# A fused transformer kernel, second attention: values taken out by ScalarE without their bias, and the second task's rows moved one to two steps sooner

**Profile.** One profiled execution on the slowest core, in us unless ns is written; L12 is line 12 of the kernel. 1 busy time (PEld: TensorE's weight loads), 2 busy tenths in 40 slices (PEclk: granted clock), 3 DMA queues, 4 the chain that ended last, 5 costly groups with the idle time before them and its releaser, 6 DMA issues. The chain is left out here.

```text
span 1181.5 us, 23055 instructions
## 1 busy us (share of the span) xinstructions
PE 1081.3 (92%) x7552; PEld 895.3 (76%) x7552; DVE 829.7 (70%) x1871; ACT 642.1 (54%) x1196; POOL 388.6 (33%) x418
## 2 busy tenths in 40 slices
PE   4799999999999999999999997899677889778995
PEld 4699999999999999999999997745463334378553
DVE  5578778778777877877887876577548675255772
ACT  2466556556656656655565654456222567634661
POOL 3434224323413413422331403463232133515231
PEclk9899999999999999999999997999887899969998
DMA  7910000000000000000000003822335300082224
GB/s 209 182 36 14 2 14 15 0 13 13 13 0 13 13 0 13 13 0 13 0 0 1 1 1 147 272 82 90 98 78 101 61 3 3 17 279 90 82 89 134
DMA packets 39636, 65.19 MB, mean 55 GB/s; under 512 B 7254, under 2 KB 30646, under 8 KB 38422
## 3 DMA queue, kind: packets, MB, share of 16 engines
q1 hardware_dynamic: 31510, 50.60, 16.3%
q0 software_dynamic: 5376, 11.17, 2.9%
q10 hardware_dynamic: 2688, 2.62, 0.7%
HBM read 39.95 MB, written 17.87 MB: 49 GB/s over the span
## 5 line engine op out<-in xcount | busy, mean ns | idle before, releaser
L553 ACT ACTIVATE a_pt_hi<-a_t_ps 128x512 fp32r<-128x512 f32 x256 | 139.4, 596 | 107.7 <-PE a_t_ps L779 107.3
L638 DVE TENSOR_REDUCE a_neg_max<-a_s_ps 128x1 f32<-128x1024 f32 x128 | 156.1, 1219 | 37.5 <-PE a_s_ps L272 37.2
L646 DVE TENSOR_TENSOR a_pt_lo<-a_t_ps,a_pt_hi 128x512 fp32r<-128x512 f32 x256 | 164.1, 682 | 8.0 <-ACT a_pt_hi L553 1.0
L441 POOL TENSOR_TENSOR a_rrms<-a_msq,a_minus_half 128x8 f32<-128x8 f32 x32 | 52.5, 1640 | 333.9 <-DVE a_msq L622 333.9
L615 DVE CUSTOM_DVE_ANT_0 a_junk<-a_qkv 128x128 f32<-128x128 f32 x256 | 99.1, 387 | 79.6 <-ACT a_qkv L517 73.6
L270 PE MATMUL a_pv_ps<-a_pt_hi,a_v_hi 128*128 128x256 f32 x512 | 154.4, 302 | 0.0
L541 ACT ACTIVATE a_probs<-a_s_ps,a_neg_max 128x1024 f32<-128x1024 f32 x128 | 143.6, 1122 | 4.1 <-DVE a_neg_max L638 4.1
L517 ACT ACTIVATE a_qkv<-a_mm_ps 128x384 f32<-128x384 f32 x124 | 61.0, 492 | 154.4 <-PE a_mm_ps L272 154.4
L272 PE MATMUL a_pv_ps<-a_pt_hi,a_v_lo 128*128 128x256 f32 x512 | 144.3, 282 | 0.0
L271 PE MATMUL a_pv_ps<-a_pt_lo,a_v_hi 128*128 128x256 f32 x512 | 144.0, 281 | 0.0
L779 PE MATMUL a_t_ps<-m_ident,a_probs 128*128 128x128 f32 x1024 | 132.9, 272 | 0.1
(11 more groups left out here) (314 smaller groups left out, 2451.0 us busy)
## 6 DMA issues: line engine op xcount, KB each, us to landing
moe_w_sb<-in_w SPq DMA_DIRECT2D x8, 1408.0 KB, 11.4
sorted_rows_moe<-m_xnt SPq DMA_DIRECT2D x8, 771.0 KB
moe_xg<-sorted_rows_moe SPq DMA_DIRECT2D x48, 128.5 KB, 2.1
a_w_raw<-in_w_qkv SPq DMA_DIRECT2D x16, 384.0 KB, 3.1
moe_w_sb<-in_w2a SPq DMA_DIRECT2D x2, 2048.0 KB, 22.7
a_wo_raw<-in_w_o SPq DMA_DIRECT2D x1, 2048.0 KB
m_rows<-results SPq DMA_DIRECT2D x8, 256.0 KB, 5.3
moe_rows<-results ACTq DMA_DIRECT2D x8, 256.0 KB, 6.0
```

The costliest lines, as they stand in the source:

```text
L441: nc.gpsimd.tensor_tensor(rrms[:, tiles, :].rearrange("p t c -> p (t c)"), msq[:, tiles, :].rearrange("p t c -> p (t c)"), minus_half[:, : ...
L553: nc.scalar.activation(pt_hi[J % 2][:, 4 * a:4 * a + 4, (t % 2) * P:(t % 2 + 1) * P], t_ps[a][:, :, :], ACT.Copy).then_inc(p_hi_out, 1)
L638: nc.vector.tensor_reduce(neg_max[:, q:q + 1], s_ps[q][:, :], AX.X, ALU.max, negate=True).then_inc(s_max, 1)
L646: nc.vector.tensor_tensor(pt_lo[t // 2 % 2][where], t_ps[a][:, :, :], f32(pt_hi[t // 2 % 2][where]), ALU.subtract).then_inc(p_lo_out, 1)
```

**Old kernel.**

| | before |
|---|---|
| median of 3 runs | 1184.41 us (1183.71 to 1185.71) |
| the profiled execution | 1183.25 us |
| its span in the trace | 1181.5 us |
| mean granted TensorE clock | 0.954 |
| PE busy | 1081.3 us (92%) |
| DVE busy | 829.7 us (70%) |
| ACT busy | 642.1 us (54%) |
| POOL busy | 388.6 us (33%) |
| VectorE row maxima, L1821 | 80, mean 1114 ns, 38.3 us idle before them |

**Reference program.**

```python
def _L0_attn_b_ref(x, w_attn, b_attn, w_proj, b_proj):
    ...
    qkv = x @ w_attn + b_attn
    q, k, v = jnp.split(qkv, 3, axis=-1)        # 16 heads of 16
    ...
    q = _apply_rope(q, cos, sin)
    k = _apply_rope(k, cos, sin)
    scores = jnp.einsum('bhtd,bhsd->bhts', q, k)
    causal = jnp.tril(jnp.ones((T, T), dtype=bool))
    scores = jnp.where(causal[None, None], scores, jnp.float32(-jnp.inf))
    attn = jax.nn.softmax(scores, axis=-1) * E ** (-0.5)
    o = jnp.einsum('bhts,bhsd->bhtd', attn, v)
    o = o.transpose(0, 2, 1, 3).reshape(B, T, E)
    return o @ w_proj + b_proj
```

**Patch.** The values leave PSUM by a ScalarE copy without their bias: the first two before the second half of the first queries is sent, the other six before the fold of the first task is copied out. The bias, multiplied once by GpSimd with 256 ** -0.5, is added by VectorE to each task's divided result. For the second task (`SUDDEN` is 1) the maxima are split after step 3 instead of 4, transposed and copied out in step 4 instead of 5, and its row moves issued in step 4 instead of 6; `lead` at step 6 is 29 instead of 26, so that the maxima units 23 to 28 stand beside step 5, and none beside steps 6 to 8. The other tasks keep their steps. `max_scores` waits for its query and key rows in every task.

```diff
--- before.py
+++ after.py
@@ -1564,6 +1564,7 @@
         START = [min(s for s, u in enumerate(KEYS) if u[0] == k) for k in range(8)]
         AHEAD = 6
 
+        SUDDEN = min(k for k in range(1, 8) if TASKS[k][1] > TASKS[k - 1][1])
 
         lead = [0] * (NU + 1)
         for s in range(NU + 1):
@@ -1571,6 +1572,8 @@
             here = END[k] + AHEAD
             if k + 1 < 8 and END[k + 1] + AHEAD > here:
                 here += (s - START[k]) * (END[k + 1] - END[k]) / (START[k + 1] - START[k])
+            if s >= START[SUDDEN]:
+                here = max(here, END[SUDDEN] + AHEAD + 3)
             lead[s] = min(NU, int(here))
         FIRST = lead[0]
 
@@ -1593,13 +1596,17 @@
         last_batch = [max(n for n, b in enumerate(batches) if b[0] == k) for k in range(8)]
         out_step = {batches[last_batch[k]][2] + LAG: k for k in range(8)}
         back_step = {batches[last_batch[k]][2] + LAG + 3: k for k in range(8)}
-        fold_step = {}
+        split_step, fold_step, rows_step = {}, {}, {}
         for k in range(1, 8):
-            s = min((s for s in range(NU) if lead[s + 1] >= min(NU, END[k] + 2)), default=NU)
-            while s in fold_step:
+            margin = 0 if k == SUDDEN else 2
+            s = min((s for s in range(NU) if lead[s + 1] >= min(NU, END[k] + margin)), default=NU)
+            while s in split_step:
                 s += 1
-            fold_step[s] = k
+            split_step[s] = k
+            fold_step[s + 1] = k
+            rows_step[s + 1 if k == SUDDEN else s + 2] = k
             assert s < START[k], (k, s)
+        assert len(fold_step) == len(rows_step) == 7
         STEPS = NU + LAG + 4
 
 
@@ -1633,6 +1640,7 @@
 
         wp_in, wp_hi_set, wp_lo_set, biased = (ak.sem("wp_in"), ak.sem("wp_hi_set"), ak.sem("wp_lo_set"),
                                                ak.sem("biased"))
+        vb_scaled, o_weighed = ak.sem("vb_scaled"), ak.sem("o_weighed")
         vb_in, ones_set, ones_in, v_set = ak.sem("vb_in"), ak.sem("ones_set"), ak.sem("ones_in"), ak.sem("v_set")
         qk_mm, qk_hi_out, qk_lo_out = ak.sem("qk_mm"), ak.sem("qk_hi_out"), ak.sem("qk_lo_out")
         pair_in = [ak.sem(f"pair_in{i}") for i in range(HB // 2)]
@@ -1737,13 +1745,15 @@
                     first_lows(half, first_lows_in[half])
                 split_max(0)
                 fold_in(0)
+                pool.wait_ge(vb_in, 16)
+                nc.gpsimd.tensor_scalar(v_bias[:, :], v_bias[:, :], float(E) ** -0.5, None, ALU.mult).then_inc(vb_scaled, 1)
                 for s in range(NU):
                     if masked_key(s):
                         cut(s)
-                    if s - 2 in fold_step:
-                        fold_in(fold_step[s - 2])
-                    if s in fold_step:
-                        split_max(fold_step[s])
+                    if s in rows_step:
+                        fold_in(rows_step[s])
+                    if s in split_step:
+                        split_max(split_step[s])
                     if s == NU // 2:
                         pool.wait_ge(wp_hi_set, 1)
                         nc.gpsimd.tensor_tensor(wp_lo[:, :, :], wp_raw[:, :, :], f32(wp_hi[:, :, :]), ALU.subtract)\
@@ -1769,7 +1779,19 @@
                                          bias=w.bias[:, col:col + 1]).then_inc(qk_hi_out, 1)
                     if n == 3:
                         first_queries(0, early_in)
+
+                def value_out(t):
+                    act.wait_ge(v_mm, t + 1)
+                    bank = value_bank(t)
+                    nc.scalar.activation(v_ext[:, t, 0:HB * VS].rearrange("p (h d) -> p h d", d=VS)[:, :, 0:DB],
+                                         bank[:, 0:E].rearrange("p (h d) -> p h d", d=DB), ACT.Copy).then_inc(v_out, 1)
+
+                act.wait_ge(v_set, 1)
+                value_out(0)
+                value_out(1)
                 first_queries(1, pair_in)
+                for t in range(2, NT):
+                    value_out(t)
 
                 def fold_out(k):
                     act.wait_ge(parts_mm, k + 1)
@@ -1799,8 +1821,8 @@
                     if s == NU // 4:
                         act.wait_ge(wp_in, 32)
                         nc.scalar.activation(wp_hi[:, :, :], wp_raw[:, :, :], ACT.Copy).then_inc(wp_hi_set, 1)
-                    if s - 1 in fold_step:
-                        fold_out(fold_step[s - 1])
+                    if s in fold_step:
+                        fold_out(fold_step[s])
                     if s in out_step:
                         out_t(out_step[s])
 
@@ -1827,16 +1849,6 @@
                         low, other = (neg[:, k, j].rearrange("p t i r -> p t (i r)") for j in range(2))
                         nc.vector.tensor_tensor(low, low, other, ALU.min).then_inc(least, 1)
 
-                def value_out(t):
-                    if t == 0:
-                        dve.wait_ge(vb_in, 16)
-                        dve.wait_ge(v_set, 1)
-                    dve.wait_ge(v_mm, t + 1)
-                    bank = value_bank(t)
-                    nc.vector.tensor_tensor(v_ext[:, t, 0:HB * VS].rearrange("p (h d) -> p h d", d=VS)[:, :, 0:DB],
-                                            bank[:, 0:E].rearrange("p (h d) -> p h d", d=DB),
-                                            v_bias[:, :].rearrange("p (h d) -> p h d", d=DB), ALU.add).then_inc(v_out, 1)
-
                 def finish(k):
                     g, c = TASKS[k]
                     dve.wait_ge(ob_t, k + 1)
@@ -1848,14 +1860,15 @@
                     nc.vector.scalar_tensor_tensor(
                         out=dst.rearrange("p t (h d) -> p t h d", d=DB), in0=got[:, :, :, 0:DB],
                         scalar=float(E) ** -0.5, in1=rsum[:, :, :].unsqueeze(3).broadcast_to([P, HALF, GH, DB]),
-                        op0=ALU.mult, op1=ALU.mult).then_inc(o_out, 1)
-
-                value_out(0)
-                value_out(1)
+                        op0=ALU.mult, op1=ALU.mult).then_inc(o_weighed, 1)
+                    dve.wait_ge(o_weighed, k + 1)
+                    if k == 0:
+                        dve.wait_ge(vb_scaled, 1)
+                    nc.vector.tensor_tensor(dst, dst, v_bias[:, g * GH * DB:(g + 1) * GH * DB].unsqueeze(1)
+                                            .broadcast_to([P, HALF, GH * DB]), ALU.add).then_inc(o_out, 1)
+
                 for i in range(FIRST):
                     max_of(i)
-                    if i % 2:
-                        value_out(2 + i // 2)
                 for s in range(STEPS):
                     if s < NU:
                         for i in beside(s):
@@ -1895,14 +1908,15 @@
 
                 def max_scores(i):
                     k, t, pairs, c0, c1 = MAXES[i]
-                    width = c1 - c0
-                    if k < 5 and i == END[k] - len(max_units(TASKS[k][1])):
+                    width, c = c1 - c0, TASKS[k][1]
+                    g = TASKS[k][0]
+                    if i == END[k] - len(max_units(c)):
                         for pair in range(2):
-                            if k < 2:
-                                pe.wait_ge((early_in, pair_in)[k][pair], 16 * 8)
-                                pe.wait_ge(first_lows_in[k][pair], 16 * 4)
+                            if g == 0:
+                                pe.wait_ge((early_in, pair_in)[c][pair], 16 * 8)
+                                pe.wait_ge(first_lows_in[c][pair], 16 * 4)
                             else:
-                                pe.wait_ge(pair_in[2 * TASKS[k][0] + pair], 16 * 12)
+                                pe.wait_ge(pair_in[2 * g + pair], 16 * 12)
                     slot_free(("max", i))
                     for j, pair in enumerate(pairs):
                         p = 2 * TASKS[k][0] + pair
@@ -1998,8 +2012,8 @@
                             max_scores(i)
                     if s in pv_step:
                         times_v(*pv_step[s])
-                    if s - 1 in fold_step:
-                        fold(fold_step[s - 1], outs)
+                    if s in fold_step:
+                        fold(fold_step[s], outs)
                         folds += 1
                     if s in back_step:
                         back(back_step[s], folds)
```

**After the run.** Change in run time: +0.3%.

Slower, by little: 1187.09 us (median of 20 runs, 1180.65 to 1193.07) against 1183.21 us for the kernel before (20 runs beside them, 1179.55 to 1193.15); the ratio is 1.003, with a 95% interval of 1.0015 to 1.0044. In a second set the changed kernel took 1184.90 us (12 runs) against 1183.56 us (17 runs), ratio 1.0022 (0.9995 to 1.0050).

A forecast was written before the change was run, and what follows sets the result against it. VectorE's maxima and TensorE's waits were taken to bound 880 to 927 us, later TensorE alone. Terms -5.6 + 1.8 + 1 = -2.8 us, plus about 1 us gained from the clock, gave 1180.8 us, range 1175.5 to 1185.5.

The forecast's parts named there:

- the first task's wait costs 1.8 us on VectorE's path: Before the first key step: the later fold copy makes that step 2 to 3 us later and VectorE's rows 1.8 us late.
- TensorE's eighth value near 891.5 us: In the first task: TensorE computes the last value near 891.5 us; its fold's moves then land near 897.
- the second task gives back 3.6 us at its first step and 2 us in the three steps without maxima: Second task: sooner fold and moves hide behind maxima units, saving 3.6 us; three steps without maxima save another 2 us.
- the bias adds cost 1 us: After the division: eight more VectorE operations of about 0.4 us, mostly beside TensorE's work, cost 1 us in all.
- the clock may give 1 us more: After the second thin stretch: if it no longer lowers the clock, up to 3 us more gain; about 1 counted.
- the second thin stretch: TensorE's 4.8 us stand until 918.2 us, before the second task; the clock stood at half speed after it.
- a way to be slower: New wait before the first key step lowers the clock sooner, the stretch at 910 again: 1187.5 us; slower overall had 0.17.

**Why the prediction was wrong.**

**The main cause.** The forecast was 1180.8 us, range 1175.5 to 1185.5, against 1187.09 and 1184.90 in the two sets. The change put ScalarE's copy of the first task's folded maxima behind all eight value copies. The row moves that follow the copy need about 4 us to be issued and land, and before they lay behind maxima units; now TensorE and VectorE both stand for them, 5.05 and 4.37 us. Two experiments show it from both sides. With this copy alone put back between the values, the changed kernel took 1179.74 us, 0.6 to 0.7% less, and became faster than the kernel before (ratio 0.9963, 0.9944 to 0.9983). With this copy alone made late, the kernel before took 1188.29 us, ratio 1.0053 (1.0032 to 1.0073). The wait was in the forecast, at 1.8 us; that is the step that failed most. Three smaller terms missed in the same direction.

**Step: the first task's wait costs 1.8 us on VectorE's path.** Right in mechanism, and only half the size. Counted from ScalarE's last copy of a query or key projection, the exponential of the first key step came 3.6 us later (18.8 instead of 15.3 us; 19.0 in a second profile), and VectorE's next maxima 3.0 us later. Against the changed kernel with the copy put back it is 4.0 to 4.2 us at the first key step and 4.5 to 5.1 at the seventeenth. The forecast's own 2 to 3 us for TensorE's first key step were nearer (3.3 measured); how 1.8 follows from them was not said. That VectorE shed eight operations of 0.41 us did not help: it stood afterwards.

The estimate also put TensorE's eighth value near 891.5 us. It was done at 893.2, 0.8 us of that because the stage began later. TensorE computes these values between the maxima units. Part of the rest may be ScalarE, which issued row moves for 4.7 us ahead of the third value, so that it left at 885.74: TensorE's fifth value waited 0.26 us for it. In the five profiles of kernels where ScalarE takes out the values, the third left 4.9, 5.3, 5.3, 5.5 and 5.6 us after that last projection copy, and the eighth 12.1, 12.8, 12.9, 13.0 and 13.0, in the same order. That was not tested by itself.

**Step: the second task gives back 3.6 us at its first step and 2 us in the three steps without maxima.** The direction held: with this part alone the kernel took 1180.45 us, ratio 0.9974 (0.9956 to 0.9991). The wait of 4.8 us was gone. From the first key step (step 0) to the seventeenth (step 16) the changed kernel took 38.3 us (38.8 in the second profile), the kernel before 42.2: 3.4 to 3.9 us instead of 5.6. The step before the task shrank by 2.8 us (7.4 instead of 10.3) and the steps behind it by 1 to 1.7; the first five took 0.2 to 0.6 us more. Six units of maxima still had to pass VectorE in the step before the task, 6.35 us, and at its end TensorE worked without a gap at half clock for 2.5 us. With the second task's part alone the same steps gave 5.5 us in its profile, as forecast: the clock was back within the task's first step, at 917 us, where in the changed kernel it came back at 928.

**Step: the bias adds cost 1 us.** Too low. One add of 0.42 us became 0.90 beside GpSimd's mask operations, and it stood ahead of the last row maxima, which came 0.9 us later for it; with 0.5 us over the steps before and 0.7 at the end of the stage that is 2.1 us by the traces. With the adds left out the kernel took 1183.21 us, 0.29 to 0.37% less, so they may cost 4 us; the intervals leave 0 to 7. The Trainium skill's page "GPSIMD Engine Reference", section "2. Architecture", says that GpSimd's read and write ports are shared with VectorE. The trace agrees: the add that started at 1017.18 was slow, and a GpSimd mask operation ran from 1017.14 to 1017.79; the five adds with no mask operation beside them took 0.42 us each.

**Step: the clock may give 1 us more.** It gave nothing. The forecast was that filling the second thin stretch would keep the clock up. But the clock fell soon after the first key step, as in the kernel before, and between 884 and 940 us it was at half speed for 31 us in both profiles of the changed kernel, where the kernel before had 24. The late copy is part of this and not all: with the copy put back it was 27 us, and the fall came there as well; with the second task's part alone it was 20. The late copy alone made it 41 us in the kernel before, and turned 4.0 us of wait into 6.3 us of time (3.8 to 8.6). The Trainium skill's page "TensorE: Matmul & The Clock Gate", Part 1, says that the throttled state is the default and activity releases it. The traces agree as far as this: in the changed kernel TensorE was busy 1.24 us of the 4 us from 892 to 896, the clock fell within the next 4 us (mean 0.66), and was 0.50 behind it. With the copy put back it was busy 2.25 of the 4 us from 888 to 892, and the clock fell at 892 too. The page also says that the point of change varies from run to run, which it tells of the start of sustained work. In mid-kernel the two profiles of the changed kernel show more than that: the fall near 965 us is there in one and absent in the other.

**The sum.** With the terms measured against the kernel before it is +3.6 (first wait), -3.9 (second task), +2.1 (bias adds) in the first profile and +3.7, -3.4, +2.1 in the second: +1.8 and +2.4 us instead of -2.8, with nothing from the clock instead of -1. The second task gave back all of the first wait by step 16 and no more; what is left is the adds, and the low stretches that some executions have. The runs say +3.6 and +2.6 us (ratios 1.0030 and 1.0022, intervals 1.0015 to 1.0044 and 0.9995 to 1.0050), with intervals that hold it. So the first set shows a loss, and the second agrees without showing one by itself. The prediction also named a way to be slower: the new wait brings the clock down sooner, the maxima-bound stretch at 910 brings it down again, and it takes 1187.5 us. The clock did fall sooner, but it did so in the kernel with the copy put back as well, which is faster; and the bias adds, no part of that way, make 2.1 us of the loss. That its time is so near to 1187.09 is in part luck.

**What stays open.** Putting the copy back gave 7 to 8 us in the runs but 5 us up to step 16 in the trace. The intervals cover that. The rest may also lie in the clock later on: one of its 11 runs had a mean clock of 0.948 or less, 12 of the changed kernel's 32. That was not tested by itself, nor whether the sooner second task makes the fall near 960 us more likely.

**What to carry to other kernels.**

When work moves to another engine, look at what stands behind it in that engine's order, not only at its busy share. ScalarE was 54% busy, and eight copies of 0.39 us were cheap; the price was one copy of 0.59 us pushed behind them, because a chain of moves with 4 us of latency hung on it. Issue the head of such a chain as soon as its input is there. If TensorE stands for 4 us, look at the clock behind it as well: here one added wait of 4.0 us cost 6.7 us by the seventeenth key step in its trace and 6.3 (3.8 to 8.6) in the runs. And don't take the clock from one profile: two of the same kernel differed by 5 us in one stretch.

**What the runs showed of the hardware.**

- The cost of an idle stretch depends on the clock behind it. One wait of 4.0 us, added alone, went with a half-clock stretch of 41 instead of 24 us and a time longer by 6.3 us (3.8 to 8.6).
- One kernel met different clocks at the same steps. In one profile of the changed kernel TensorE was busy 3.29 of the 4 us from 960 to 964, and the clock fell to 0.69 and then 0.50 (means of 4 us); in the other it was busy 2.86 of these 4 us, and the clock stayed at 1.00. The fall cost 5.0 us over ten steps.
- DMA issues on ScalarE's queue hold back the computation behind them: six issues took 4.7 us here, and the copy behind them started 0.04 us after the last, though TensorE had its input 2.6 us before.
- A VectorE add of two SBUF operands took 0.42 us alone and 0.90 or 0.67 us beside GpSimd's mask operations.
